# Graph attention over sorted edges: z in four PSUM banks, the radial features turned ahead of z

**Trace summary.** How to read it: one execution, slowest core, us unless ns; L and a number is a source line. 1 busy time by engine, 2 the same in 40 slices (tenths; PEclk the granted TensorE clock), 3 DMA queues, 4 the chain that set the end, 5 groups by cost and what they waited for, 6 DMA issues and landing times. The chain is left out here.

```text
span 3647.3 us, 70242 instructions
## 1 busy us (share of the span) xinstructions
PE 2614.5 (72%) x16661; PEld 1948.7 (53%) x16662; DVE 1505.4 (41%) x4246; ACT 1384.9 (38%) x4315; POOL 1688.5 (46%) x1885
## 2 busy tenths in 40 slices
PE   5418777777777777778777777677767777677876
PEld 3305555555555555556555555555555555555655
DVE  5304343344434433434343434334434434343466
ACT  3203333334344433334343434333434433343451
POOL 3752545445445544455455454454544444454300
PEclk9759888888888888888888888888888888888899
DMA  5222222222222222223222222222222222222214
GB/s 155 76 61 55 64 64 63 63 64 65 64 64 68 65 64 64 63 63 68 60 67 64 62 64 65 61 65 62 66 62 62 64 62 65 63 67 63 53 36 141
DMA packets 293488, 244.91 MB, mean 67 GB/s; under 512 B 168344, under 2 KB 264825, under 8 KB 293043
## 3 DMA queue, kind: packets, MB, share of 16 engines
q1 hardware_dynamic: 235278, 124.65, 14.4%
q0 software_dynamic: 55232, 114.70, 11.5%
q10 hardware_dynamic: 2532, 0.53, 0.1%
HBM read 228.23 MB, written 13.89 MB: 66 GB/s over the span
## 5 line engine op out<-in xcount | busy, mean ns | idle before, releaser
L754 POOL DMA_INDIRECT xl_g<-xl_table,src_tab x1708 | 1624.6, 951 | 1689.0 <-DVE msg L966 1236.2
L835 PE MATMUL banks<-msg,onehot 128*128 128x177 f32 x3416 | 757.7, 362 | 717.8 <-ACT rbfT L888 681.9
L835 PEld LDWEIGHTS banks<-msg,onehot 128*128 128x128 f32 x3416 | 578.9, 210 | 925.2 <-ACT rbfT L888 699.3
L972 DVE SCALAR_TENSOR_TENSOR uT<-banks,relu 128x256 f32<-128x256 f32 x854 | 342.3, 421 | 1430.9 <-issue 1336.4
L885 ACT ACTIVATE relu<-banks 128x256 f32<-128x256 f32 x854 | 302.8, 379 | 1418.4 <-remote 1029.7
L780 PE MATMUL banks<-ident,xl_g 128*128 128x128 f32 x3416 | 554.9, 311 | 1.1 <-issue 1.1
L770 PE MATMUL banks<-onehotT,xr_parts 128*128 128x256 bf16 x2562 | 442.3, 318 | 142.5 <-DVE uT L972 102.0
L873 ACT ACTIVATE distance<-iota_n,minus_slot 128x128 f32<-128x128 f32 x1708 | 541.5, 393 | 0.3
L951 DVE TENSOR_TENSOR acc<-acc,banks 128x177 f32 x854 | 290.2, 340 | 553.6 <-PE banks L835 213.1
L780 PEld LDWEIGHTS banks<-ident,xl_g 128*128 128x128 f32 x3416 | 470.1, 213 | 63.7 <-issue 25.9
L770 PEld LDWEIGHTS banks<-onehotT,xr_parts 128*128 x2562 | 282.9, 112 | 244.2 <-issue 164.0
(11 more groups left out here) (189 smaller groups left out, 1539.7 us busy)
## 6 DMA issues: line engine op xcount, KB each, us to landing
slot_bc<-slot_dram SPq DMA_DIRECT2D x427, 128.0 KB
xl_g<-xl_table,src_tab POOLq DMA_INDIRECT x1708
rbf<-in_edge_attr SPq DMA_DIRECT2D x854, 32.0 KB
masks<-masks_dram SPq DMA_DIRECT2D x864, 12.1 KB
x_sb<-in_x SPq DMA_DIRECT2D x6, 1024.0 KB, 14.3
x_in<-in_x SPq DMA_DIRECT2D x6, 896.0 KB, 8.4
out<-result SPq DMA_DIRECT2D x6, 896.0 KB, 5.1
xl_table<-lr_sb SPq DMA_DIRECT2D x49, 64.0 KB, 1.5
```

The source lines that it names most:

```text
L754: pool.indirect_dma_start(out=xl_g[:, k % RING, t], out_offset=None, in_=xl_table, in_offset=bass.IndirectOffsetOnAxis(ap=src_tab[:, e:e + ...
L835: mm = nc.tensor.matmul(U_ps[h], onehot[:, j % 2, t], msg[:, j % 2, t], start=i == 0, stop=i == PT - 1)
L972: nc.vector.scalar_tensor_tensor(out=uT[:, s % 2, h * PIECE:(h + 1) * PIECE], in0=z_ps[h], scalar=SLOPE, in1=relu[:, h], op0=ALU.mult, op1 ...
```

**Old kernel.**

- median of 3 runs: 3656.67 us (3644.26 to 3670.72)
- the profiled execution: 3649.02 us, span 3647.3 us
- mean granted TensorE clock: 0.849
- TensorE matmul busy: 2614.5 us (72%)
- VectorE busy: 1505.4 us (41%)
- ScalarE busy: 1384.9 us (38%)
- GpSimd busy: 1688.5 us (46%)
- stretch 270 to 1000 us: TensorE busy: 553.88 of 730 us
- stretch 2000 to 3400 us: TensorE busy: 1035.32 of 1400 us

**Computes.**

```python
xm = x @ W_n2m.T
ea = rbf @ W_r2m.T
# each node also gets a loop edge, whose ea is the mean of its incoming ea
xl = (xm @ Wl.T + bl).reshape(n, h, d)
xr = (xm @ Wr.T + br).reshape(n, h, d)
e = (ea_f @ We.T).reshape(-1, h, d)
u = leaky_relu(xl[src_f] + xr[dst_f] + e, 0.2)
logits = einsum('ehd,hd->eh', u, att)
mx = segment_max(logits, dst_f, num_segments=n)
p = exp(logits - mx[dst_f])
denom = segment_sum(p, dst_f, num_segments=n)
alpha = p / denom[dst_f]
out = segment_sum(xl[src_f] * alpha[:, :, None], dst_f, num_segments=n) + bias
return out @ W_m2n.T
```

**Modification.** z gets two pairs of banks, used in turn, and relu two buffers, so z of a turn no longer waits for u of the turn before. The next turn's radial features are turned ahead of z rather than behind it, and ScalarE copies them ahead of relu; they lie in bank 7, with the small rows of the batch's maximum, and both halves of the sums U share bank 6. The logits have one bank and are copied to SBUF by ScalarE once per batch; the scans read the copy. In the last stage the relu of z goes ahead of the copy of gatT, and the means of the next round are made after the z of this one.

```diff
@@ -656,8 +656,9 @@
         xl_g = sb("xl_g", [P, RING, TILES, D_MSG])
         onehotT = sb("onehotT", [P, 4, GROUP], BF16)
         rbfT = sb("rbfT", [P, 2, P])
-        relu = sb("relu", [P, SPLIT, PIECE])
+        relu = sb("relu", [P, 2, SPLIT, PIECE])
         uT = sb("uT", [P, 2, GROUP])
+        LT = sb("LT", [P, PIECE])
...
@@ -676,12 +677,13 @@
         last_node = sb("last_node", [P, 3, 2])
         factor = sb("factor", [P, HEADS])
 
-        z_ps = [banks[:, h, 0:PIECE] for h in range(SPLIT)]
-        rbfT_ps, LT_ps = banks[:, 2, 0:P], [banks[:, 3 + 3 * par, 0:PIECE] for par in (0, 1)]
-        turned = banks[:, 4].rearrange("p (i c r) -> p i c r", i=2, c=PT)
-        w_ps = banks[:, 4].rearrange("p (i t r) -> p i t r", i=2, t=TILES)[:, 0]
-        wm_ps = banks[:, 4].rearrange("p (i t r) -> p t r i", i=2, t=TILES)
-        U_ps = banks[:, 5, 0:AGG], banks[:, 2, P:P + AGG]
+        z_ps = [[banks[:, SPLIT * par + h, 0:PIECE] for h in range(SPLIT)] for par in (0, 1)]
+        LT_ps = banks[:, 4, 0:PIECE]
+        turned = banks[:, 5].rearrange("p (i c r) -> p i c r", i=2, c=PT)
+        w_ps = banks[:, 5].rearrange("p (i t r) -> p i t r", i=2, t=TILES)[:, 0]
+        wm_ps = banks[:, 5].rearrange("p (i t r) -> p t r i", i=2, t=TILES)
+        U_ps = [banks[:, 6, h * AGG:(h + 1) * AGG] for h in range(SPLIT)]
+        rbfT_ps = banks[:, 7, 3 * P:4 * P]
         ends_ps = banks[0:1, 7].rearrange("p (i r) -> p i r", i=4)
         ends_back, factor_ps = banks[:, 7, 0:2], banks[:, 7, 8:8 + HEADS]
 
...
@@ -759,41 +761,50 @@
         def _(pe):
             pe.wait_ge(set_up, SET_UP)
             for k, s, r in sweep(pe, first, *looped, last_turn, UNROLL, UNROLL):
+                if inside(k + 1, STEPS):
+                    n = (s + 1) % RING
+                    pe.wait_ge(loads[n], (r * (UNROLL // RING) + (s + 1) // RING + 1) * FULL)
+                    if inside(k, STEPS):
+                        pe.wait_ge(rbfT_ready, k + 1)
+                    b = batch_at(s, r, ENDS + 1)
+                    if has(b):
+                        pe.wait_ge(seq_ready, 2 * b + 2)
+                    b = batch_at(s, r, SPREAD + 1)
+                    if has(b):
+                        pe.wait_ge(ends_ready, b + 1)
+                    b = batch_at(s, r, SCALE)
+                    if has(b):
+                        pe.wait_ge(factor_ready, b + 1)
+                    nc.tensor.transpose(rbfT_ps, rbf[:, n], ident[:]).then_inc(rbfT_done, 1)
                 if inside(k, STEPS):
                     n, n4 = s % 2, s % 4
                     w = entries(nc, mybir.EngineType.PE, win_tab, k, WINDOWS - 1)
                     pe.wait_ge(ohT_ready, k + 1)
-                    if inside(k - 1, STEPS):
-                        pe.wait_ge(u_ready, Z * k)
+                    if inside(k - 2, STEPS):
+                        pe.wait_ge(u_ready, Z * (k - 1))
...
                     pe.wait_ge(rbfT_ready, k + 1)
...
                     pe.wait_ge(gathers[s % RING], (r * (UNROLL // RING) + s // RING + 1) * GATHERED)
...
-                if inside(k + 1, STEPS):
-                    n = (s + 1) % RING
-                    pe.wait_ge(loads[n], (r * (UNROLL // RING) + (s + 1) // RING + 1) * FULL)
-                    if inside(k, STEPS):
-                        pe.wait_ge(rbfT_ready, k + 1)
-                    if inside(k - LAG - 1, STEPS):
-                        pe.wait_ge(added, TICK * (k - LAG))
-                    nc.tensor.transpose(rbfT_ps, rbf[:, n], ident[:]).then_inc(rbfT_done, 1)
                 b = batch_at(s, r, ENDS)
                 if has(b):
                     at_m = ((s - ENDS) // BATCH - 1) % MRING
                     pe.wait_ge(run_done, b + 1)
                     if inside(b - 1, BATCHES):
                         pe.wait_ge(factor_ready, b)
+                    if inside(k + 1, STEPS):
+                        pe.wait_ge(rbfT_ready, k + 2)
                     for i, column in enumerate((run_max[:, 0:1], run_max[:, PIECE - 1:PIECE], masks[:, at_m, 0:1],
                                                 masks[:, at_m, LAST - 1:LAST])):
                         unit = ident if i < 2 else ident16
@@ -804,19 +815,21 @@
                 b = batch_at(s, r, SPREAD)
                 if has(b):
                     pe.wait_ge(ends_listed, 2 * b + 2)
+                    if inside(k + 1, STEPS):
+                        pe.wait_ge(rbfT_ready, k + 2)
                     for i in (0, 1):
                         mm = nc.tensor.matmul(ends_back[:, i:i + 1], end_row[:, i], ones[0:1, 0:1],
                                               start=True, stop=True)
                     mm.then_inc(back_done, 1)
                 if inside(k - 1, STEPS):
                     n, i = (s - 1) % 2, (s - 1) % BATCH
-                    b, par = r * (UNROLL // BATCH) + (s - 1) // BATCH, (s - 1) // BATCH % 2
+                    b = r * (UNROLL // BATCH) + (s - 1) // BATCH
                     pe.wait_ge(u_ready, Z * k)
-                    if i == 0 and inside(b - 2, BATCHES):
-                        pe.wait_ge(below_ready, b - 1)
+                    if i == 0 and inside(b - 1, BATCHES):
+                        pe.wait_ge(LT_ready, b)
                     last = i == BATCH - 1 or (isinstance(k, int) and k == STEPS)
                     for h in range(SPLIT):
-                        mm = nc.tensor.matmul(LT_ps[par][h * ROWS:(h + 1) * ROWS],
+                        mm = nc.tensor.matmul(LT_ps[h * ROWS:(h + 1) * ROWS],
                                               att_pad[:, ROWS - HEADS - i * HEADS:2 * ROWS - HEADS - i * HEADS],
                                               uT[:, n, h * PIECE:(h + 1) * PIECE], start=i == 0, stop=last)
                     mm.then_inc(L_done, 1)
@@ -825,11 +838,9 @@
                     pe.wait_ge(msg_ready, TICK * (k - LAG + 1))
                     pe.wait_ge(attr_ready, TICK * (k - LAG + 1))
                     pe.wait_ge(oh_ready, TICK * (k - LAG + 1))
+                    if inside(k - LAG - 1, STEPS):
+                        pe.wait_ge(added, TICK * (k - LAG))
                     for h in range(SPLIT):
-                        if inside(k - LAG - 1, STEPS):
-                            pe.wait_ge(added, TICK * (k - LAG - 1) + (1, TICK)[h])
-                        if h and inside(k + 1, STEPS):
-                            pe.wait_ge(rbfT_ready, k + 2)
                         for i in range(PT):
                             t = i * SPLIT + h
                             mm = nc.tensor.matmul(U_ps[h], onehot[:, j % 2, t], msg[:, j % 2, t],
@@ -877,19 +890,26 @@
                         act.wait_ge(agg_done, TICK * (k - LAG))
                     nc.scalar.activation(onehot[:, m % 2], distance[:], ACT.Relu, scale=-1.0, bias=1.0
                                          ).then_inc(oh_ready, TICK)
+                if inside(k + 1, STEPS):
+                    act.wait_ge(rbfT_done, k + 2)
+                    nc.scalar.activation(rbfT[:, (s + 1) % 2], rbfT_ps, ACT.Copy).then_inc(rbfT_ready, 1)
                 if inside(k, STEPS):
                     for h in range(SPLIT):
                         act.wait_ge(z_done, Z * k + (2, Z)[h])
-                        if inside(k - 1, STEPS):
-                            act.wait_ge(u_ready, Z * (k - 1) + (2, Z)[h])
-                        nc.scalar.activation(relu[:, h], z_ps[h], ACT.Relu, scale=1.0 - SLOPE).then_inc(relu_ready, 2 + h)
-                if inside(k + 1, STEPS):
-                    act.wait_ge(rbfT_done, k + 2)
-                    nc.scalar.activation(rbfT[:, (s + 1) % 2], rbfT_ps, ACT.Copy).then_inc(rbfT_ready, 1)
+                        if inside(k - 2, STEPS):
+                            act.wait_ge(u_ready, Z * (k - 2) + (2, Z)[h])
+                        nc.scalar.activation(relu[:, s % 2, h], z_ps[s % 2][h], ACT.Relu, scale=1.0 - SLOPE
+                                             ).then_inc(relu_ready, 2 + h)
                 if inside(k - LAG + 1, STEPS):
                     nc.scalar.activation(msg[:, m % 2, :, CNT:AGG].rearrange("p (i h) k -> p i h k", i=PT),
                                          rbf[:, m % RING].rearrange("p (h i k) -> p i h k", h=SPLIT, i=PT), ACT.Copy
                                          ).then_inc(attr_ready, TICK)
+                b = batch_at(s, r, COPY)
+                if has(b):
+                    act.wait_ge(L_done, min(b * BATCH + BATCH, STEPS) if isinstance(b, int) else b * BATCH + BATCH)
+                    if inside(b - 1, BATCHES):
+                        act.wait_ge(below_ready, b)
+                    nc.scalar.activation(LT[:], LT_ps, ACT.Copy).then_inc(LT_ready, 1)
                 b = batch_at(s, r, ENDS)
                 if has(b):
                     act.wait_ge(ends_done, b + 1)
@@ -944,8 +964,8 @@
                         b = r * (UNROLL // BATCH) + (s - LAG - 1) // BATCH
                         if inside(b - 1, BATCHES):
```

(69 more changed lines are left out.)

**Estimate beforehand.** The prediction took TensorE's order in the edge loop to bound the kernel. From 3657 us it took 390 for work under pauses, 40 for clock and 6 in the last stage: about 3220 us, range 2980 to 3600.

**Effect.** The kernel needs nearly the same time, 0.43% more.

The changed kernel takes 3669.94 us (median of 42 runs, 3650.87 to 3702.11) against 3656.69 us before: ratio 1.0043, 95% interval 1.0026 to 1.0059. The profiled execution spans 3656.4 us at a mean granted clock of 0.821 (before: 3647.3 us, 0.849).

What follows compares the result with a forecast made beforehand.

Steps and rivals of the forecast that it cites:

- TensorE's order bounds the kernel: In the edge loop: TensorE does nearly everything in turn, and its standing still costs, 681.9 us waiting for copied features.
- ScalarE's pause ahead of relu: In the edge loop: 7.41 us before relu that no work explains; cause unknown, assumed to stay after the change.
- The main term: Edge loop: TensorE works on during ScalarE's pauses, about 4 us of cover, mean 2.9 us, times 135: 390 us saved.
- The 40 us for clock: Shorter pauses should cost a little less clock, perhaps 40 us saved.
- The 6 us in the last stage: Last stage: relu no longer waits behind gatT, so u follows about 1 us earlier in six rounds, some 6 us.
- The other side: Pauses stay uncovered as TensorE is held; three new waits ahead of z add about 110 us: 3760 us; slower 0.12.

**Why the prediction was wrong.**

The main cause: the loop's pace is set by GpSimd's gathers, which hold back TensorE's signals while they are issued back to back, four or eight in a run. The change gives TensorE more to do in that time, but nothing that it finishes is seen before the run has ended, and the next messages, and so the next gathers, start no sooner. With the gathers left out the kernel before takes 2567.67 us instead of 3654, and the changed one 2610.76; with the same bytes loaded through SyncE the changed one takes 2506.23.

- The step that TensorE's order bounds the kernel failed. TensorE's wait of 681.9 us for the copied features was the end of a ring: GpSimd waits 1236.2 us for the messages of VectorE, these wait for relu and u, relu for TensorE's signal, and that for the end of GpSimd's run. The change took the wait away and left the ring; GpSimd still waits 1226.6 us.
- ScalarE's pause ahead of relu was taken to have an unknown cause that the change leaves in place, with TensorE free to work under it. This is the step that broke the sum. It was the wait that the prediction had wrong: the pause was given to ScalarE because the row stood on ScalarE. By the semaphore records it was z's signal that came more than 8 us late. The Trainium skill, "Perfetto Trace Analysis", section "Per-instruction lifecycle: what the profiler-reported window actually captures", says that a matmul's reported end is estimated and that the spread of its semaphore lies outside the reported window; this trace agrees, with a matmul that by its row had ended by 1694.3 us and signalled at 1702.6.
- The main term was about 4 us of work that TensorE can do in a pause, 2.9 us on average, in 135 places: 390 us. TensorE did run on: 46 matmuls begun in the silence over a run of eight at the median, 31 before. But the term came to nothing. The gain was about 0.15 us a turn, and it was given back: 158 runs of eight gathers instead of 94, in which a turn takes 7.87 us and not 7.37. The turns behind these runs took 3115 us before and 3113 after. That runs pair up because messages come closer together is argued from the traces and was not tried by itself.
- The 40 us for clock were read from no row. The pauses did not get shorter, and the mean granted clock fell from 0.849 to 0.821. Where the pauses are gone it is higher: 0.948 with the change and without gathers.
- The 6 us in the last stage were right: 116.3 to 110.5 us.
- Put at nothing without a reason: the one bank for both halves of U. From the last transpose to the last sum, where no gather disturbs, the changed kernel takes 65.9 us and not 52.2; with the gathers left out it is 65.5 and 52.3. These 14 us, less the 6 of the last stage, are about what the profiled execution lost (9 us). The shared bank as the reason is read from the order of the waits and was not tried by itself.
- The other side, that TensorE itself is held and that the new waits ahead of z cost 110 us, came near to the cause (it is the signals that are held, not the matmuls) and had the price wrong: the transpose's waits for the small copies come to 18 us (11.9 + 5.1 + 1.2 in the rows), and the time ended 13 us above that of before.

**What to carry to other kernels.**

A wait whose releaser the profile doesn't name must be explained before its hiding is priced: look for what another engine, GpSimd above all, does over the same microseconds, and whether the pause ends with it. An engine that waits as long after a change as before it (GpSimd, 1236 and 1227 us here) is a sign that the ring through it sets the pace. Leaving out one engine's work is a cheap way to learn what it costs the others: here GpSimd's gathers, 46% of the span busy, cost the kernel before 30% of its time.

**What was not expected of the hardware.**

TensorE's signals stop while GpSimd issues indirect DMAs back to back: for more than 6 us in 93 of 94 runs of eight, until 1.72 us (median) after the last gather's end. About half of TensorE's recorded signals (each set against the last row before it that updates the same semaphore) came more than 0.1 us behind their matmul, up to 7.7 us (8.6 with the change); with the gathers left out, or the rows loaded through SyncE, none came more than 0.03 us behind. ScalarE and VectorE signalled within 0.02 us in all seven traces. The matmuls were done by then, for their signals come in a burst. Late in such a silence the changed kernel's TensorE crawls at one matmul in about 0.7 us. Making GpSimd wait between groups of four took the kernel before from 3664 to 3283 us. Why the issuing holds back TensorE alone stays open.
